# Second layer of a two-layer language tower: where batch 0's routing and scatter, batch 1's projection and the expert pairs stand in the order of the work

## What was changed

Four things are moved:

- Batch 0's projection and routing of the second layer are woven in from unit 4 on, one step after every five of the attention; its 32 scatters follow as steps of their own, one after every three. One more clearing of sorted rows is done a unit earlier.
- Behind the attention comes batch 1's projection, then the pairs of both batches as steps of the ring of eight banks, with batch 1's routing steps one by one between them. The combining of batch 0's tokens stands in the same list.
- Two of the eight loads of the expert weights are issued after the last staging of values, before the attention ends. The first four pairs' sorted rows are loaded ahead of the other six. VectorE waits for the part of the weights that a pair can need, no longer for all.
- Batch 1's turned attention output gets a place of its own (`oTb1`, in the third key buffer).

The bodies of the pair functions (turn, up, down, columns, relu, result, weights, combine) move into the step lists with the same instructions; only their PSUM banks and waits are the ring's.

```diff
+def expert_steps(q):
+    out = [("qt", q + 2)] if q + 2 < len(PAIRS) else []
+    if 0 <= q + 1 < len(PAIRS):
+        out.append(("qu", q + 1))
+    return out + ([("qd", q)] if q >= 0 else [])
+
+def ending():
+    out, rest, done = [("left",)] + project_steps(1), route_steps(1), 0
+    for q in range(-2, len(PAIRS)):
+        for s in expert_steps(q):
+            out += [s] + rest[:1]
+            rest = rest[1:]
+        behind = q - GFIRST[1] - 9
+        if behind >= 0 and behind % 3 == 0 and done < GROUPS[0][1]:
+            out.append(("qc", done))
+            done += 1
+    return out + [("qc", t) for t in range(done, NT)]
...
+        oTb1 = ks[:, 2, :, :].rearrange("p h t -> p (h t)").bitcast(F32).rearrange("p (a k t) -> p a k t", a=2, k=KD)
...
-        seq1 = weave(seq1, seq1.index(("scores", NU - 1, 0, 0)), 1, project_steps(0) + route_steps(0))
+        seq1 = weave(seq1, seq1.index(("scores", NU // 2, 2, 0)), 5, project_steps(0) + route_steps(0))
+        seq1 = weave(seq1, seq1.index(("xeid", 0)) + 1, 3, [("xsc", 0, t, k) for t in range(8) for k in range(TOP1)])
...
-                 Steps(PLANS[1], [(RING, seq1), (WIDE, [("left",)] + project_steps(1)), ((0, 1), route_steps(1))])]
+                 Steps(PLANS[1], [(RING, seq1), (WIDE, ending())])]
...
-                    if layer == 1:
+                    if layer == 1 and v < 7:
                         clear_rows(v - 2)
+                    if layer == 1 and v == 6:
+                        clear_rows(5)
...
-            sp.wait_ge(dve_left, 5)
-            sp.wait_ge(act_left, 5)
-            for i in range(8):
-                e = slice(i * E1 // 8, (i + 1) * E1 // 8)
-                sp.dma_start(wbig[:, e, :], e_w[:, e, :]).then_inc(wbig_in, 16)
...
-            for q in range(NXG):
-                load_pair(q)
+            sp.wait_ge(vst_in[1], NU)
+            for i in range(8):
+                if i == 2:
+                    sp.wait_ge(dve_left, 5)
+                    sp.wait_ge(act_left, 5)
+                    for q in range(NXG):
+                        load_pair(q)
+                e = slice(i * E1 // 8, (i + 1) * E1 // 8)
+                sp.dma_start(wbig[:, e, :], e_w[:, e, :]).then_inc(wbig_in[i if i < 4 else 2 + i // 2], 16)
...
+                    elif what == "xsc":
+                        scatter(*i)
...
-            for b in range(B):
-                for t in range(8):
-                    for k in range(TOP1):
-                        scatter(b, t, k)
+            for t in range(8):
+                for k in range(TOP1):
+                    scatter(1, t, k)
...
+                def expert_weights(q):
+                    g, j = PAIRS[q]
+                    if j == 0:
+                        bank, n = steps.bank_uses(("xeid", g))
+                        dve.wait_ge(free[bank], n)
+                    if q >= NW:
+                        dve.wait_ge(mx_mm[1], steps.where[("qd", q - NW)][0] + 1)
+                    for i in range(6):
+                        if 4 * (i if i < 4 else 2 * i - 4) <= min(2 * j + 1, E1 - 1):
+                            dve.wait_ge(wbig_in[i], 16 if i < 4 else 32)
+                    for i in range(2):
+                        e = dve.value_load(eidi[0:1, g, 2 * j + i:2 * j + i + 1], min_val=0, max_val=E1 - 1)
+                        ins = nc.vector.tensor_copy(wbuf[:, q % NW, i, :].unsqueeze(1), wbig[:, ds(e, 1), :])
+                    ins.then_inc(w_in, 1)
...
-            dve.wait_ge(wbig_in, 16 * 8)
-            for q in range(len(PAIRS)):
-                pair_weights(q)
...
-            pairs(-2, len(PAIRS))
```

More of the change, by code:

```diff
@@ L114 @@
 RINGED = ("max", "maxrow", "turn", "xot", "xpr", "xtr", "xgate", "xrank", "xeid",
-          "sup", "sdn", "pt", "pu", "pd", "ytr", "lat", "pc", "vv", "fmax")
+          "sup", "sdn", "pt", "pu", "pd", "ytr", "lat", "pc", "vv", "fmax", "qt", "qu", "qd")
 RING, WIDE = (4, 5, 7), (4, 5, 7, 0, 1, 2, 3, 6)
@@ L440, in lm_tower @@
         vst_in = [sem(f"unit_values{l}") for l in range(2)]
-        wbig_in, xs_clear = sem("expert_weights_in"), sem("sorted_rows_cleared")
+        wbig_in, xs_clear = [sem(f"expert_weights_in{i}") for i in range(6)], sem("sorted_rows_cleared")
         hit_in, eidc_in, pos_in = ([sem(f"{n}{l}") for l in range(2)]
@@ L450, in lm_tower @@
         xg_in = [sem(f"pair_rows_in{a}") for a in range(NXG)]
-        x_turned, x_cols, w_in = sem("pair_turned"), sem("pair_columns"), sem("pair_weights")
-        e_up, h_in, e_dn, y_in = sem("pair_up"), sem("pair_relu"), sem("pair_down"), sem("pair_result")
+        w_in, y_in = sem("pair_weights"), sem("pair_result")
         y_out = [sem(f"pair_stored{a}") for a in range(NY)]
@@ L649, in load_pair @@
                 if q >= NXG:
-                    sp.wait_ge(x_turned, q - NXG + 1)
+                    sp.wait_ge(mx_mm[1], STEPS[1].where[("qt", q - NXG)][0] + 1)
                 sp.dma_start(xg[:, q % NXG, :, :],
@@ L1134, in keep_values, with combine @@
                     dve.sem_inc(free[bank], 1)
+                def expert_weights(q):
[12 more added lines that the diff above has]
+                    ins.then_inc(w_in, 1)
+                def combine(t):
+                    dve.wait_ge(yg_in[t % NYG], 16 * TOP0 * B + 16 * TOP1 * (t // NYG + 1))
+                    for k in range(TOP1):
+                        ins = nc.vector.scalar_tensor_tensor(h[:, t, :], yg[:, t % NYG, k, :], rx8[:, t, k:k + 1],
+                                                             h[:, t, :], ALU.mult, ALU.add)
+                        if k < TOP1 - 1:
+                            link(ins)
+                    ins.then_inc(combined, 1)
                 nc.vector.memset(r_scan[:, :, 0:16], 0.0)
@@ L1169, in attention_dve @@
                         combine0(*i)
+                    elif what == "qt":
+                        expert_weights(*i)
+                    elif what == "qc":
+                        combine(*i)
                     elif what == "ystat":
@@ L1345, in out_half @@
                     act.wait_ge(mx_mm[layer], k + 1)
-                    nc.scalar.activation(oTb[:, c, kd, :], ps[:, bank, :], ACT.Copy).then_inc(free[bank], 1)
+                    nc.scalar.activation((oTb1 if layer and b else oTb)[:, c, kd, :], ps[:, bank, :], ACT.Copy).then_inc(free[bank], 1)
                 def batch_sd(i, b):
@@ L1428, in piece_parts, with expert_columns, expert_relu, expert_result @@
                     act.sem_inc(free[bank], 1)
+                def expert_columns(q, k, bank):
+                    act.wait_ge(mx_mm[1], k + 1)
+                    nc.scalar.activation(xgT[:, q % 2, :, :, :].rearrange("p i k t -> p (i k t)"), ps[:, bank, :],
+                                         ACT.Copy).then_inc(free[bank], 1)
+                def expert_relu(q, k, bank):
+                    act.wait_ge(mx_mm[1], k + 1)
+                    nc.scalar.activation(hT[:, q % 2, :, :].rearrange("p i t -> p (i t)"), ps[:, bank, 0:2 * P],
+                                         ACT.Relu).then_inc(free[bank], 1)
+                def expert_result(q, k, bank):
+                    act.wait_ge(mx_mm[1], k + 1)
+                    if q >= NY:
+                        act.wait_ge(y_out[q % NY], 16 * (q // NY))
+                    nc.scalar.activation(yb[:, q % NY, :, :].rearrange("p i d -> p (i d)"), ps[:, bank, :], ACT.Copy)\
+                      .then_inc(y_in, 1)
+                    act.wait_ge(y_in, q + 1)
+                    act.sem_inc(free[bank], 1)
                 for what, *i, at in steps.all:
@@ L1432, in attention_act @@
                         probs(*i)
+                    elif what == "qt":
+                        expert_columns(*i, *at[:2])
+                    elif what == "qu":
+                        expert_relu(*i, *at[:2])
+                    elif what == "qd":
+                        expert_result(*i, *at[:2])
                     elif what == "turn" and i == [NU - 1, 1]:
@@ L1505, in _ @@
             act.sem_inc(act_left, 1)
[L1507 to L1534, removed]
         @block.tensor
@@ L1552, in transposes @@
                 mm.then_inc(tr_mm, 1)
[L1554 to L1591, removed]
-                    if q + 2 < len(PAIRS):
-                        pair_turn(q + 2)
-                    if 0 <= q + 1 < len(PAIRS):
-                        pair_up(q + 1)
-                    if q >= 0:
-                        pair_down(q)
             def attention_pe(layer):
@@ L1693, in product @@
                             mm = pe.matmul(ps[:, bank, t * D:(t + 1) * D],
-                                           oTb[:, c, k, (2 * half + t) * P:(2 * half + t + 1) * P],
+                                           (oTb1 if layer and b else oTb)[:, c, k, (2 * half + t) * P:(2 * half + t + 1) * P],
                                            (wo_sb, wq_sb)[layer][:, k, :],
@@ L1834, in value_rows, with expert_turn, expert_up, expert_down @@
                     mm.then_inc(mx_mm[0], 1)
```

(32 more changed lines are left out.)

## The computation

```python
# attention, 16 heads of 16 elements, causal
q = x @ wq_lat @ wq_heads; k = x @ wk_lat @ wk_heads; v = x @ wv_lat @ wv_heads
att = softmax(where(causal, einsum('bhqd,bhkd->bhqk', q, k) * SCALE, -inf))
h = h + einsum('bhqk,bhkd->bhqd', att, v) @ w_proj + b_proj      # projection
# experts: 32, size 128, 4 for each token
xt = layernorm(h)
gates = sigmoid(einsum('nd,ed->ne', xt, expert_sel))
sel_val, sel_idx = top_k(gates, 4)                                # routing
scores = relu(einsum('nd,edf->nef', xt, keys)) * gate_full[:, :, None]
out = h + einsum('nef,efv->nv', scores, values)
```

## The kernel as it stood

| | |
|---|---|
| median of 3 runs | 1032.11 us (1031.95 to 1042.13) |
| the profiled execution, its own time | 1027.48 us |
| its span | 1025.7 us |
| mean granted TensorE clock | 0.906 of full speed |
| busy: TensorE / VectorE / ScalarE / GpSimd | 834.1 / 655.2 / 505.6 / 374.1 us |
| weight loads of TensorE | 493.6 us |
| DMA | 134.90 MB, mean 132 GB/s |

### Its profile

One profiled execution on the slowest core, in us unless ns is written; L12 is line 12 of the kernel. 1 busy time (PEld: TensorE's weight loads), 2 busy tenths in 40 slices (PEclk: granted clock), 3 DMA queues, 4 the chain that ended last, 5 costly groups with the idle time before them and its releaser, 6 DMA issues.

```text
span 1025.7 us, 15931 instructions
## 1 busy us (share of the span) xinstructions
PE 834.1 (81%) x5260; PEld 493.6 (48%) x5260; DVE 655.2 (64%) x1645; ACT 505.6 (49%) x789; POOL 374.1 (36%) x437
## 2 busy tenths in 40 slices
PE   4757889999989876985779999999967399999800
PEld 2424433333556754642334444444543388988700
DVE  2487377777428577788788888888454633346523
ACT  1231236677653587343136666666654156665500
POOL 7681600000005546658112222222116674064165
PEclk9888969999979899998779999999989599999955
DMA  5112762532404244127665666885005799798553
GB/s 144 25 62 52 160 127 41 78 44 42 134 4 166 68 138 129 46 73 137 144 89 125 132 118 123 164 165 144 2 1 198 315 302 293 238 305 277 188 164 102
DMA packets 133104, 134.90 MB, mean 132 GB/s; under 512 B 13936, under 2 KB 116512, under 8 KB 131872
## 3 DMA queue, kind: packets, MB, share of 16 engines
q1 hardware_dynamic: 123920, 107.66, 41.7%
q0 software_dynamic: 9104, 26.23, 8.7%
HBM read 73.92 MB, written 65.82 MB: 136 GB/s over the span
## 4 chain that ended last, share of the span: by engine, by line
PE 61%; DVE 13%; POOL 9%; issue 6%; DMA 5%; ACT 4%; SPq 1%; DVEq 0%; POOLq 0%; ACTq 0%
PE ps L1637 11%; PE ps L1659 10%; PE ps L1620 8%; PE ps L1575 6%; PE ps L1586 5%; POOL sorted_x L787 3%; POOL oN L868 3%; PE ps L1562 3%; DMA ks<-k_parts 2%; PE ps L1760 2%; PE ps L1693 2%; PE ps L1750 2%; PE ps L1647 2%; POOL sorted_x L812 2%; DVE mA L928 1%
## 5 line engine op out<-in xcount | busy, mean ns | idle before, releaser
L1336 ACT ACTIVATE arena<-ps 128x1024 f32<-128x1024 f32 (+5 forms) x288 | 240.6, 881 | 157.5 <-PE ps L1620 156.2
L1659 PE MATMUL ps<-ks,arena 96*128 96x307 bf16 (+4 forms) x640 | 183.0, 335 | 26.8 <-DMA ks<-k_parts 18.6
L1620 PE MATMUL ps<-arena,ks 97*128 97x512 bf16 (+5 forms) x576 | 152.6, 349 | 3.0 <-DMA arena<-mT 2.4
L928 DVE TENSOR_REDUCE mA<-ps 128x1 f32<-128x512 f32 (+3 forms) x216 | 135.4, 665 | 28.8 <-PE ps L1664 19.6
L1637 PE MATMUL ps<-arena 128*32 128x512 f32 (+5 forms) x1152 | 135.4, 542 | 1.9 <-ACT arena L1336 0.6
L1659 PEld LDWEIGHTS ps<-ks,arena 96*128 96x128 bf16 x640 | 57.6, 99 | 152.2 <-issue 46.4
L928 DVE TENSOR_REDUCE mbf<-ps 128x1 bf16<-128x307 f32 x256 | 103.5, 472 | 19.9 <-PE ps L1659 19.2
L1266 DVE COPY tail<-wbig 128x512 f32 x128 | 55.6, 435 | 82.0 <-issue 48.2
L868 POOL DMA_INDIRECT oN<-sorted_y,wk_sb x64 | 61.8, 965 | 95.4 <-DMA sorted_y<-tail 66.1
L754 POOL TENSOR_TENSOR post<-eps 128x1 f32<-128x1 f32 x64 | 12.3, 193 | 195.1 <-ACT arena L1336 195.1
L1575 PE MATMUL ps<-tail 128*128 128x128 f32 x512 | 69.6, 279 | 8.2 <-issue 5.5
(11 more groups left out here) (225 smaller groups left out, 1420.6 us busy)
## 6 DMA issues: line engine op xcount, KB each, us to landing
ks<-sorted_x SPq DMA_DIRECT2D x64, 256.0 KB, 4.0
sorted_y<-tail SPq DMA_DIRECT2D x64, 256.0 KB, 3.1
sorted_x<-wk_sb SPq DMA_DIRECT2D x10, 1280.0 KB, 8.8
arena<-q_parts SPq DMA_DIRECT2D x96, 128.0 KB, 5.0
wbig<-in_e_w SPq DMA_DIRECT2D x8, 1024.0 KB, 16.2
q_parts<-arena SPq DMA_DIRECT2D x16, 384.0 KB, 2.5
ks<-k_parts SPq DMA_DIRECT2D x48, 128.0 KB, 7.3
sorted_x<-wk_sb SPq DMA_DIRECT2D x2, 1792.0 KB, 11.7
```

Source lines behind the costliest of these rows:

```text
L928: nc.vector.tensor_reduce(o, ps[:, bank, 0:per * w].rearrange("p (j k) -> p j k", j=per), AX.X, ALU.max).then_inc(free[bank], 1)
L1336: nc.scalar.activation(pT[0:n, g % 2, 2 * pair:2 * pair + 2, 0:w], ps[0:n, 2 * pair:2 * pair + 2, 0:w], ACT.Exp).then_inc(p_in[layer], 1)
L1620: mm = pe.matmul(ps[0:n, 2 * pair + j, 0:w], ks[0:QROWS + 1, a, hd, c * chunk:c * chunk + n], qs[0:QROWS + 1, a, hd, qh * QW + q0:qh * QW ...
L1659: mm = pe.matmul(ps[:, bank, j * w:(j + 1) * w], qs[0:QROWS, a, hd + j, qt * P:(qt + 1) * P], ks[0:QROWS, a, hd + j, k0:k0 + w], start=(j ...
```

## Forecast, written ahead of the run

TensorE was taken to bound the attention, and behind that the order of the work; 7 us saved in the attention and 10 before the first pair, 17 of 1032, gave 1015 us, range 998 to 1029.

## Timing with the edit

New time over old: 1.0165, so slower.

The changed kernel took 1050.11 us (median of 4 runs, 1049.49 to 1055.03); the kernel before took 1033.66 us with a fourth run among its times. The ratio is 1.0165, with a 95% interval of 1.012 to 1.021: about 17 us slower. The profiled execution took 1050.29 us with a span of 1048.6 us, against 1025.7 us of span before.

The account below looks back on a forecast made before the run.

Parts of the forecast that it names:

- TensorE bounds the units ahead of the last one: Second layer's attention before its last unit: TensorE, busy 129.08 of 130 us, is the bound, with VectorE at 107.35.
- Of the 10.7 us of idle time 7 are saved: Last attention unit: spreading batch 0's projection and routing over units 4 to 6 takes their waits off TensorE's path, saving 7 us.
- The rival: Units 4 to 7: VectorE and GpSimd hold up maxima and probabilities, stretching 116 us by a fifth; slower by over 1%: 0.08.
- the full gain of 17 us: Whole kernel: forecast saving of 17 of 1032 us, 7 in the attention and 10 between attention and first pair.
- The way from attention to pairs shrinks by 10 us: Attention's end to first pair: with batch 0's rows scattered earlier, 34 us shrink, 10 saved.
- The sum: Attention to first pair: 34 us become about 17 for batch 1's projection, plus some 7 for its routing on VectorE.
- The wait that I read as the only bound: Before the pairs: the first pair starts at 820.36 us, right behind batch 0's last scatter and the load of its rows.
- The pairs and the last gathers only move forward: Kernel's end: pairs (74 us) and last gathers (49.7 us with TensorE idle) only start earlier.
- The expert weights should just arrive: Behind the attention: six of eight weight loads should just arrive within the 17 us of batch 1's projection.

## Afterwards

### Why the prediction was wrong

The prediction was 1015 us, 17 us faster; the kernel took 1050.1 us against 1033.7, ratio 1.0165. The main cause: batch 0's routing and scatters were moved into units in which VectorE (which reads the row maxima) and GpSimd (which makes the causal cuts) already serve TensorE in order, and the second layer's attention became 13.9 us longer (257.7 to 271.6 us), while what lies behind the attention did not get shorter (245.8 to 248.6 us).

- **"TensorE bounds the units ahead of the last one" was right, and the conclusion from it was wrong.** Because TensorE had no idle time there (129.08 of 130 us busy), every wait put into these units lengthens them. In the last unit of the kernel before, by contrast, there are no maxima to be read, and projection and routing filled that room.
- **"Of the 10.7 us of idle time 7 are saved" failed.** With the projection alone spread from unit 4 and no scatter, the attention was 1.3 us shorter than before, and TensorE idled 12.1 us of it against 11.3: none of the 7 us came. Part of that idle time was never the weave's: the last unit with nothing woven in still leaves TensorE idle for 4.8 of 31.2 us. With the routing spread as well the attention was 6.4 us longer: its VectorE chain stands in front of maxima, and maxima in front of it, with three PSUM banks between. With the 32 scatters added it was another 8.8 us longer. Each holds GpSimd for 1.27 us, the causal cuts queue behind them, and TensorE loses 4.7 us waiting and 4.0 us at a lower granted clock (0.79 against 0.94 over that stretch). These shares come from one trace of each kernel. The medians give the same signs and other sizes: 8.6 us for the routing and 3.0 for the scatters, with a start of the second layer that differs by up to 10.6 us among these kernels for a reason that stays open.
- **The rival was named, and mis-sized.** I had written that VectorE and GpSimd might hold up maxima and probabilities, by a fifth of 116 us, and gave slower by over 1% a chance of 0.08. The mechanism is what happened, with 13.9 us and not 23; that case was to end near 1038 us because it still counted on the full gain of 17 us, which did not come. VectorE's 83% busy share didn't say that it would be too busy; what counts is in what order its work stands, and how long TensorE can go on without it.
- **"The way from attention to pairs shrinks by 10 us" failed.** The sum put it at 34 us before (786 to 820; the attention ends at 781.0, so it is 39.4) and at 17 for batch 1's projection plus 7 for its routing after. The first pair did start sooner, 27.2 us behind the attention's end. But the sum's 17 us were an estimate of half a stretch and too small: the projection takes 22.7 us in the kernel before and took 27.3 in the changed one. And what was saved ahead of the first pair came back among the pairs: TensorE idled 5.9 us up to the first pair against 20.5, and 19.0 us from there to the last down product against 8.2. Of the 10 us 3.8 were saved as idle time, and the same 1135 matmuls were busy 6.6 us longer, 4.6 of them in the projection, at a granted clock of 0.74 against 0.91. That makes the 2.8 us by which this part grew.
- **The wait that I read as the only bound wasn't alone.** The chain of waits came from the last scatter and its rows at 820.36 us. Batch 1's routing on VectorE had ended at 817.9 us, only 2.5 us earlier, with 12.93 us of VectorE work between 803.7 and 820.4, and in that kernel's order it stands ahead of all pairs. With batch 0's scatters left out altogether, weave and clearing as before and the changed order behind the attention, the second layer took 503.7 us against 503.5: in the changed order, hiding the scatter could bring nothing over the kernel before. By stretches the +2.8 us of the changed kernel are: the projection's 27.3 us against 22.7, from its end to pairs that run steadily 19.9 against 25.3, and the steady pairs 149.2 against 145.6. The last term, 3.6 us, I haven't isolated.
- **"The pairs and the last gathers only move forward"** held for the length of the gathers, 51.1 us in both, but they moved back.
- **"The expert weights should just arrive" held:** the trace shows no wait for them in the changed kernel.
- **Missed altogether: the clearing.** One more clearing of sorted rows is issued ahead of the last unit's keys. With the weave in its old place and no scatter of batch 0, that costs TensorE a wait of 7.8 us, and 10.1 us of attention (268.6 against 258.5 with the clearing put back). In the changed kernel itself TensorE waits only 0.3 us there (its weight load 0.8), because it comes to the last unit later anyway; so the clearing doesn't explain the 17 us, but it would have eaten a gain.

### What to carry to other kernels

A chain that waits is cheap beside work that has room, and dear in front of work that has none: before routing, scatters or conversions are moved between the steps of a saturated stage, ask for each engine what will stand behind them in its queue, and how many buffers TensorE can use up meanwhile. When one wait ends a chain, look for the next one that ends just ahead of it, and ask whether idle time that goes in front of a stage will come back inside it: a first pair that starts 12 us sooner is no gain while the pairs wait for routing. Leaving the suspected cost out wholly tells what hiding it can bring at most, if all the rest stays in its old order. And a transfer that is moved "a little earlier" takes its place in front of somebody else's.

### What the runs showed of the hardware that I had not expected

- Over eight kernels with the same first layer the second layer started between 522.2 and 534.8 us, in one profiled execution each. The cause stays open; a change of under one per cent has to be read behind such a point, in the trace.
- The same stretch can be granted another clock. Batch 1's projection took 27.3 us at 0.74 in the changed kernel and 22.7 us at 0.90 in the same kernel without batch 0's scatters, though both come to it out of the same last unit at full clock (6.79 and 6.84 of 8 us busy), with a gap in TensorE's work (1.68 and 1.64 of 3 us busy). In the changed kernel the clock stood at half in the 3 us that followed (0.50), in the other at full (1.00). The Trainium skill (TensorE: Matmul & The Clock Gate, section What's actually happening) calls half rate the default, and full rate what recent activity releases; the two traces agree in that the fall comes behind a gap, and they show that much the same gap doesn't always bring it.
- Four clearing DMAs in a row, 6144 KB, held the queue of DMA issues for 14.6 us, although an issue doesn't wait for its transfer to end: the two of 1280 KB alone held it for 3.5 us and landed 8.7 us after their issue, in the median.
